# The prologue of a four-layer sequence kernel: load order, load semaphores and the place of the modulation

### Which function is being tuned?

```python
def layer0(x, c, ...):                       # selective scan (512 channels, 16 states)
    shift, scale, gate = split(silu(c) @ W_ada + b_ada, 3)
    h = layernorm(x) * gamma + beta
    h = h * (1 + scale) + shift
    h = h[:, perm]                           # gather of the sequence by an index
    return x + gate * mamba(h)[:, inv_perm]  # conv of 4 taps, scan, silu gate
def layer1(x, emb, src_mask, ...):           # softmax attention, 16 heads, additive mask
    ...
    scale, shift = split(silu(emb) @ emb_w + emb_b, 2)
    return x + silu(layernorm(y) * (1 + scale) + shift) @ out_w + out_b
def layer2(x, c, ...): ...                   # as layer 0, without the gather
def layer3(x, emb, src_mask, ...): ...       # linear attention, masked keys, modulated as layer 1
x = layer0(x, c); x = layer1(x, c, m1); x = layer2(x, c); x = layer3(x, c, m3)
```

### What was edited?

- SyncE asks for the five blocks of modulation weights first, each with a semaphore of its own, and the three bias tiles between them. After them come the projection weights, then the output and attention weights, on two more semaphores.
- ScalarE issues eight small loads (`c`, the column table, rows, index, masks) on one semaphore, and then the load of the first `x`, at the very start.
- VectorE makes masks, split rows, taps, the one-hot matrix, diagonals and `a_neg` first, waits for the mask stores, clears two tiles, and only then adds the modulation biases and makes `coef`.
- SyncE stores taps, rows and masks after it has issued the loads, and the gates last.
- ScalarE's wait for the stored gates moves from the start of the groups to the first load of gates. TensorE waits for the projection weights before the groups, and for the other weights at the first output part.
- The taps of the second scan layer are staged in `k4` instead of `u`, as `u` holds modulation weights.
- The rest of the diff re-wraps lines of the table of places, with the same numbers.

```diff
-        loaded = sem("loaded")
+        small_in = sem("small_inputs_in")
+        bias_in = sem("modulation_bias_in")
+        mod_in = [sem(f"modulation_weight{k}_in") for k in range(5)]
+        loaded = [sem("weights0_in"), sem("other_weights_in")]
...
-        taps_stage = [taps, u]
+        taps_stage = [taps, k4[:].rearrange("p a b -> p (a b)").rearrange("p (k t) -> p k t", k=len(ON_PE))]
...
         def load_for_back(act, l, g):
+            if g == 0:
+                act.wait_ge(gates_out, 32)
...
-            if l == 0:
+            if l == 0 and g:
                 load_x(act, g)
...
+            if (l, g) == (0, 0):
+                pe.wait_ge(loaded[1], total_loads[1])
             pe.wait_ge(sc[l].of("yg3"), sc[l].upto(g, "yg3"))
...
-        DVE_READY = 12
+        DVE_READY = 5
+        SMALLS = 16 * 8
...
         def _(sp):
-            n = 0
-            loads = [(c_raw, ...), (cols[:, :], a["cols"]), (row_stage, a["rows"])]
...
-            for dst, src in loads:
-                sp.dma_start(dst, src).then_inc(loaded, 16)
...
-            sp.wait_ge(p_dve, 5)
...
-            sp.wait_ge(gates_out, 32)
-            sp.wait_ge(p_dve, 10)
...
+            for k in range(5):
+                sp.dma_start(w_mod[k][:, :, :], ...).then_inc(mod_in[k], 16)
+                if k < 3:
+                    w = 1024 if k < 2 else 512
+                    sp.dma_start(mod_bias[k]..., ...).then_inc(bias_in, 16)
+            loads = [[], []]
             for l in range(2):
+                loads[l] += [(w_in[l][:, :, :], ...), (w_xp[l][:, :, :], ...), (w_dt[l][0:DTR, :], ...), ...]
+            loads[1] += [(w_out[l][:, :, :], ...) for l in range(2)]
+            loads[1] += [(w_att[w][:, :, :], ...) for w in w_att]
+            for part in range(2):
+                for dst, src in loads[part]:
+                    sp.dma_start(dst, src).then_inc(loaded[part], 16)
+                total_loads.append(16 * len(loads[part]))
             sp.wait_ge(p_taps, 1)
             for l in range(2):
                 sp.dma_start(taps_dram[l], taps_stage[l][:, 0:len(ON_PE), :]).then_inc(taps_out, 16)
             sp.wait_ge(p_rows, 1)
             for k, part in enumerate((rows_hi, rows_lo)):
                 sp.dma_start(rows_dram[k], part.bitcast(F32)).then_inc(rows_out, 16)
+            sp.wait_ge(p_dve, 3)
+            sp.dma_start(mask_dram[0], mask_hi.bitcast(F32)).then_inc(masks_out, 16)
+            sp.dma_start(mask_dram[1], mb[0:B, :].bitcast(F32)).then_inc(masks_out, 16)
+            sp.dma_start(kmask_dram, key_rows).then_inc(masks_out, 16)
             sp.wait_ge(rows_out, 32)
             sp.dma_start(rows[0:2, :, :].bitcast(F32), rows_dram).then_inc(rows_in, 16)
+            sp.wait_ge(p_mod, 5)
+            for l in range(2):
...
+                sp.dma_start(gates_dram[l], src[0:B, at0:at0 + D]).then_inc(gates_out, 16)
+            sp.wait_ge(gates_out, 32)
             sp.wait_ge(taps_out, 32)
             all_iterations(sp, "sp")
...
         def _(act):
-            act.wait_ge(loaded, total_loads[0])
+            smalls = [(c_raw, ...), (cols[:, :], a["cols"]), (row_stage, a["rows"]), (idx_i, ...),
+                      (amask[:, :, :], ...), (kmask_col[:, :, :], ...), (mask_rows, ...), (key_rows_i, ...)]
+            for dst, src in smalls:
+                act.dma_start(dst, src).then_inc(small_in, 16)
+            load_x(act, 0)
+            act.wait_ge(small_in, SMALLS)
             nc.scalar.activation(c_act, c_raw, ACT.Silu).then_inc(p_act, 1)
...
             act.wait_ge(p_dve, DVE_READY)
-            act.wait_ge(gates_out, 32)
             act.wait_ge(taps_out, 32)
...
                 if k >= 3:
-                    pe.wait_ge(p_dve, k - 2)
+                    pe.wait_ge(p_mod, k - 2)
+                pe.wait_ge(mod_in[k], 16)
...
             pe.wait_ge(rows_in, 16)
+            pe.wait_ge(loaded[0], total_loads[0])
             all_iterations(pe, "pe")
...
         def _(dve):
-            dve.wait_ge(loaded, total_loads[0])
+            dve.wait_ge(p_pool, pool_steps[0])
+            dve.wait_ge(small_in, SMALLS)
+            # masks, key rows, kvalid, rows_hi/rows_lo, mask split, iota    (moved here)
+            # taps of both layers -> p_taps, onehot, extra, diag_d, a_neg  (moved here)
+            dve.wait_ge(masks_out, 48)
+            nc.vector.memset(mb[:, :].bitcast(F32), 0.0)
+            nc.vector.memset(small[:, :], 0.0)
+            dve.wait_ge(bias_in, 48)
             for k in range(5):
                 dve.wait_ge(p_pe, k + 1)
...
-                                        ALU.add).then_inc(p_dve, 1)
+                                        ALU.add).then_inc(p_mod, 1)
             dve.wait_ge(p_pe, 6)
             # modT, 1 + scale, coef                                        (as before)
...
             for k in range(AHEAD + 1):
-                nc.vector.memset(da[k][:, :, :, 0:1], 0.0)
-            dve.wait_ge(masks_out, 48)
-            nc.vector.memset(mb[:, :].bitcast(F32), 0.0)
-            nc.vector.memset(small[:, :], 0.0).then_inc(p_dve, 1)
+                ins = nc.vector.memset(da[k][:, :, :, 0:1], 0.0)
+            ins.then_inc(p_dve, 1)
             dve.wait_ge(p_dve, DVE_READY)
             all_iterations(dve, "dve")
```

More of the change, by code:

```diff
@@ L217 @@
         "attn_a": {
[3 rows of a table removed]
-            "act": [1.433, 1.767, 1.933, 3.6, 4.35, 4.6, 4.85, 6.6, 10.267, 10.433, 10.6, 10.767, 10.933, 12.6,
-                   13.35, 13.6, 13.85, 15.575, 15.65, 15.725, 15.875, 15.95, 16.025, 16.3, 16.5, 16.7, 16.9,
-                   17.433, 17.767, 18.6, 19.6],
[3 rows of a table added]
+            "act": [1.433, 1.767, 1.933, 3.6, 4.35, 4.6, 4.85, 6.6, 10.267, 10.433, 10.6, 10.767, 10.933,
+                    12.6, 13.35, 13.6, 13.85, 15.575, 15.65, 15.725, 15.875, 15.95, 16.025, 16.3, 16.5,
+                    16.7, 16.9, 17.433, 17.767, 18.6, 19.6],
             "dve": [0.777, 0.888, 7.11, 7.22, 8.165, 8.391, 8.452, 8.513, 8.574, 8.635, 8.695, 8.756, 8.817,
-                   8.878, 8.939, 9.132, 9.198, 9.264, 9.553, 9.777, 18.464, 18.598, 18.732, 18.866, 21.066,
-                   21.132],
+                    8.878, 8.939, 9.132, 9.198, 9.264, 9.553, 9.777, 18.464, 18.598, 18.732, 18.866, 21.066,
+                    21.132],
             "pool": [1.883, 19.3, 21.217],
@@ L280 @@
         "attn_b": {
[3 rows of a table removed]
-            "act": [-50, 0.033, 0.067, 1.433, 1.767, 3.6, 4.433, 4.767, 9.35, 9.6, 9.725, 9.85, 12.225, 12.35,
-                   12.475, 12.6, 12.725, 12.85, 12.975, 13.6, 15.575, 15.65, 15.725, 15.8, 15.875, 15.95,
-                   16.025, 16.267, 17.35, 17.6, 17.85],
[3 rows of a table added]
+            "act": [-50, 0.033, 0.067, 1.433, 1.767, 3.6, 4.433, 4.767, 9.35, 9.6, 9.725, 9.85, 12.225,
+                    12.35, 12.475, 12.6, 12.725, 12.85, 12.975, 13.6, 15.575, 15.65, 15.725, 15.8, 15.875,
+                    15.95, 16.025, 16.267, 17.35, 17.6, 17.85],
             "dve": [-67.333, -34.667, 5.165, 5.498, 5.665, 5.832, 6.165, 6.553, 6.777, 7.082, 7.165, 7.248,
-                   7.665, 8.165, 8.498, 8.665, 9.082, 9.165, 9.248, 9.553, 17.464, 17.598, 17.732, 17.866,
-                   20.047, 20.141],
+                    7.665, 8.165, 8.498, 8.665, 9.082, 9.165, 9.248, 9.553, 17.464, 17.598, 17.732, 17.866,
+                    20.047, 20.141],
             "pool": [-50, 17.8, 20.217],
@@ L309 @@
             "act": [16.6, 16.767, 16.933, 19.433, 20.9, 23.671, 23.757, 23.843, 24.014, 27.3, 27.5, 27.7],
-            "dve": [16.777, 17.165, 20.094, 20.236, 20.665, 22.165, 23.11, 23.22, 23.665, 24.165, 26.11, 26.464,
-                   26.598, 28.497, 28.665],
+            "dve": [16.777, 17.165, 20.094, 20.236, 20.665, 22.165, 23.11, 23.22, 23.665, 24.165, 26.11,
+                    26.464, 26.598, 28.497, 28.665],
             "pool": [17.45, 26.8, 28.8],
@@ L332 @@
             "pe": [6.8, 7.55, 7.8, 9.5, 9.7, 9.9, 10.3, 10.767, 11.033, 11.5, 11.7, 11.9, 12.1, 12.5, 12.9,
[2 rows of a table removed]
[L335 to L340, removed]
[2 rows of a table added]
+            "act": [6.35, 6.6, 6.85, 8.35, 8.6, 10.433, 10.767, 11.767, 12.656, 12.767, 12.878, 12.989,
+                    13.433, 13.767, 14.6, 15.575, 15.65, 15.8, 15.875, 15.95, 16.025, 16.35, 16.475, 16.6,
+                    16.725, 16.85, 16.975, 17.6, 19.3, 19.7, 19.9],
+            "dve": [5.832, 5.916, 11.414, 11.665, 11.749, 11.832, 11.916, 12.027, 12.055, 12.082, 12.11,
+                    12.137, 12.193, 12.248, 12.275, 12.303, 12.464, 12.598, 12.732, 12.866, 19.11, 19.165,
+                    19.22, 19.275, 21.665, 23.082],
             "pool": [6.3, 19.8, 20.8],
@@ L361 @@
             "dve": [12.165, 12.22, 14.553, 14.777, 15.553, 15.777, 17.165, 18.665, 19.055, 20.665, 23.665,
-                   25.11, 25.22, 29.11, 29.665],
+                    25.11, 25.22, 29.11, 29.665],
             "pool": [12.3, 24.717, 24.883],
@@ L383 @@
```

(197 more changed lines are left out.)

12 lines of the change are left out of this document (7 added, 5 removed), and 30 rows, old and new, of the table PLACES.

### What does the profiler show before the change?

How to read it: one execution, slowest core, us unless ns; L and a number is a source line. 1 busy time by engine, 2 the same in 40 slices (tenths; PEclk the granted TensorE clock), 3 DMA queues, 4 the chain that set the end, 5 groups by cost and what they waited for, 6 DMA issues and landing times.

```text
span 5280.2 us, 54864 instructions
## 1 busy us (share of the span) xinstructions
PE 4393.2 (83%) x16792; PEld 2394.4 (45%) x16792; DVE 4660.1 (88%) x4552; ACT 3299.1 (62%) x5598; POOL 4057.6 (77%) x2840
## 2 busy tenths in 40 slices
PE   3777888888888888888888888888888888888765
PEld 1344444444444444444454444445444444444433
DVE  2894899989999999998999999998999999998573
ACT  2464566666766676776666667676666766666352
POOL 1873787878878887887888788787878888786472
PEclk8787899989999998998999999898999999999777
DMA  4763676766767676776767676675767767675361
GB/s 154 246 223 105 218 239 232 237 224 236 259 220 241 225 244 225 243 245 220 246 222 244 230 246 240 220 247 207 244 230 242 246 228 251 212 246 194 106 227 55
DMA packets 355050, 1164.53 MB, mean 221 GB/s; under 512 B 39347, under 2 KB 79330, under 8 KB 354758
## 3 DMA queue, kind: packets, MB, share of 16 engines
q1 hardware_dynamic: 310598, 1106.42, 61.5%
q10 hardware_dynamic: 44160, 54.60, 3.1%
HBM read 1140.78 MB, written 20.10 MB: 220 GB/s over the span
## 4 chain that ended last, share of the span: by engine, by line
DVE 46%; PE 25%; issue 14%; ACT 7%; DMA 4%; POOL 4%; SPq 1%; ACTq 0%; DVEq 0%; POOLq 0%
DVE hw L1233 24%; DVE ps L1219 11%; PE ps L1471 4%; PE ps L1120 3%; PE ps L892 3%; ACT da L1169 2%; PE ps L1333 2%; PE ps L901 2%; DMA bs<-bc_scratch 2%; DVE mx L1591 2%; POOL hw L1251 2%; PE ps L1498 2%; DVE stats L818 1%; ACT L769 1%; DMA xhat<-in_x 1%
## 5 line engine op out<-in xcount | busy, mean ns | idle before, releaser
L1251 POOL TENSOR_TENSOR hw<-hw,cs 128x1024 f32<-128x1024 f32 x1024 | 2415.7, 2359 | 504.2 <-DVE hw L1233 461.5
L1233 DVE TENSOR_TENSOR_SCAN hw<-da,ps 128x1024 f32<-128x1024 f32 x1024 | 2335.4, 2281 | 24.3 <-PE ps L1120 3.3
L1169 ACT ACTIVATE da<-dt,a_neg 128x510 f32<-128x510 f32 x2048 | 1330.7, 711 | 231.3 <-DVE hw L1233 228.4
L1258 POOL TENSOR_TENSOR hw<-hw 128x512 f32<-128x512 f32 x1024 | 1300.1, 1270 | 69.6
L1219 DVE TENSOR_TENSOR ps<-ps,bs 128x1024 f32<-128x1024 f32 x1024 | 1257.1, 1228 | 69.3 <-DMA bs<-bc_scratch 34.3
L1120 PE MATMUL ps<-hw,ident 128*128 128x512 f32 x2048 | 1140.9, 660 | 62.4 <-POOL hw L1258 61.6
L1120 PEld LDWEIGHTS ps<-hw,ident 128*128 128x128 f32 x2048 | 394.2, 208 | 470.1 <-issue 298.9
L892 PE MATMUL ps<-hT,w_in 128*128 128x512 f32 x1024 | 520.7, 639 | 92.7 <-DVE dt L1080 56.6
L1566 ACT ACTIVATE pts<-ps 128x512 f32<-128x512 f32 x512 | 278.6, 592 | 342.9 <-PE ps L1498 342.9
L769 ACT ACT_TABLE_LOAD x345 | 442.6, 1283 | 6.2
L1471 PE MATMUL ps<-k,q 32*128 32x256 f32 x2048 | 344.4, 461 | 90.3 <-DVE mx L1591 83.0
(11 more groups left out here) (180 smaller groups left out, 5458.3 us busy)
## 6 DMA issues: line engine op xcount, KB each, us to landing
bs<-bc_scratch SPq DMA_DIRECT2D x1024, 512.0 KB, 4.9
cs<-bc_scratch SPq DMA_DIRECT2D x1024, 512.0 KB, 3.7
taps<-taps_scratch SPq DMA_DIRECT2D x32, 512.0 KB, 7.2
xhat<-in_x ACTq DMA_DIRECT2D x16, 512.0 KB, 5.0
gate<-gates_scratch ACTq DMA_DIRECT2D x64, 128.0 KB, 5.6
x_b<-in_x ACTq DMA_DIRECT2D x16, 512.0 KB, 10.6
x_scratch<-x_b ACTq DMA_DIRECT2D x16, 512.0 KB, 3.3
x_c<-x_scratch ACTq DMA_DIRECT2D x16, 512.0 KB, 6.0
```

Of the source, the lines that this page charges most:

```text
L1169: ins = nc.scalar.activation(da[q % (AHEAD + 1)][:, k, :, 1:S], dt_[:, c, :].rearrange("p (b s) -> p b s", b=GB)[:, :, 1:S], ACT.Exp, scal ...
L1233: nc.vector.tensor_tensor_scan(tile[:, :, :].rearrange("p n t -> p (n t)"), da[s % (AHEAD + 1)][:, :, :, :].rearrange("p n b s -> p (n b s)"),
L1251: nc.gpsimd.tensor_tensor(tile[:, :, :], tile[:, :, :], cs[s % C_RING][:, :, :], ALU.mult)\
L1258: nc.gpsimd.tensor_tensor(tile[:, 0, :], tile[:, 0, :], tile[:, 1, :], ALU.add)\
```

### What were the times without the change?

| what | value |
|---|---|
| median of three executions | 5300.58 us (5304.56, 5294.7, 5300.58) |
| span of the profiled execution, first to last instruction | 5280.2 us |
| VectorE busy | 4660.1 us (88%) |
| TensorE busy | 4393.2 us (83%) |
| GpSimd busy | 4057.6 us (77%) |
| ScalarE busy | 3299.1 us (62%) |
| mean granted TensorE clock | 0.916 of full speed |
| first statistics of x on VectorE | 82.30 us from the start |

### What was expected?

The prediction took the prologue chain before the first statistics as what the change moves: 44.5 + 1 + 9 + 5.8 = 60.3 us against 82.30, 22 us earlier. Likeliest 5279 us, between 5266 and 5288; chance of faster 0.90.

### Did it help?

The kernel needs nearly the same time, 0.36% less.

The changed kernel takes 5281.03 us (median of 20 executions, 5265.48 to 5293.61) against 5300.6 us (median of 20, 5283.99 to 5327.07). The ratio is 0.9964, 95% interval 0.9954 to 0.9974: 19 us less, between 14 and 24.

What follows compares the result with a forecast made beforehand.

Steps and rivals of the forecast that it cites:

- VectorE would wait for the stored masks: Prologue: VectorE adds no modulation bias before the masks are stored; with three PSUM banks TensorE does only three of five blocks.
- the stores would land behind all weights: Mask stores, on the same queue behind all weights and the taps, were put as landed at 44.5 us.
- the end of the weights: Load queue in the prologue: about the same bytes as before, so the weights end at 40 to 41 us.
- the stores at 3.6 more: Same queue after the weights: the taps' store takes 3.6 us more, with masks landed at 44.5 us.
- One us to the first freed bank: VectorE after the mask wait: three bias adds free the PSUM banks, about 1 us to the first.
- Nine us for the last two blocks: TensorE modulation: the two blocks left start on an idle engine at granted clock 0.50 and take 9 us.
- A tail of 5.8 to the statistics: End of prologue: from the last modulation matmul to a_neg takes 5.8 us, as before the change.
- Sum 60.3: Start of the statistics: 44.5 + 1 + 9 + 5.8 = 60.3 us against 82.30, 22 us earlier.
- the gain to be what the start moves by: From the start of the statistics to the end the program is unchanged, so the 22 us earlier start is the gain.
- the scans take the head start back: Long scan part: run differences and granted clock shifts take back the head start, 5300 us; chance of same time 0.08.
- The upside case: Prologue: masks sooner, all five blocks unblocked from about 15 us, chain near 40, giving 5258 us; no chance of its own.

### Why was the prediction right?

**The main cause.** The first group starts 21.5 us earlier (first statistics at 60.78 us against 82.30) and the time falls by 19 us (14 to 24). The work behind that start is the same. What the kernel lost was serial prologue work: before, it waited for the last of all loads (39.79 us), then ran modulation, tables, a store of the taps and a load of x one after the other. With all other parts of the change kept and only one common wait for all loads put back, the statistics start at 69.6 us. So of the move of the start about 12.7 us come from tables, stores and x running beside other work, and about 8.8 us from semaphores that let work begin under the loads, with the loads in the order that this needs; no run parts the order from the semaphores. The time of that kernel bears the 12.7 out only in part: it was 4 us faster than before (between 11 faster and 3 slower). x alone moves the start by 2.65 us: asked for late again, the start is 63.43.

**The chain was forecast term by term.** VectorE would wait for the stored masks before any bias is added, and the stores would land behind all weights, at 44.5 us. Measured: 44.87. The two parts of that term were less exact than their sum: the end of the weights was put at 40 to 41 us and the stores at 3.6 more. The changed kernel's trace does not show the weights' end, but with one common wait put back the last weight load landed at 42.4 us; if it did so here too, the stores added 2.5 us, and the sum came close because two errors cancel, which is luck. One us to the first freed bank, TensorE again at 45.5: measured 45.87. Nine us for the last two blocks, as TensorE would come out of a pause at half clock: measured 9.06, with a granted clock of 0.50 (the 1.2 GHz level) for 30 to 50 us. A tail of 5.8 to the statistics: measured 5.85. Sum 60.3, measured 60.78. With the mask wait moved behind the modulation, the same five blocks ran through in 19.98 us, and the start came at 46.52, 14.3 us earlier. So this wait is what held the change at 21.5 us.

**The shift arrives at the end, all of it or nearly.** The forecast took the gain to be what the start moves by, as the program behind it is unchanged. This was the less certain step: the two profiled executions differ by only 0.8 us in span. Over 20 executions each, 19.6 us of the 21.5 show in the medians. With the mask wait behind the modulation the start is 35.8 us earlier than before and the time 32 us less (23 to 42); with the modulation ahead of the tables 31.3 us gave 28 (20 to 37); with the start held back by 74.0 us, by making a table 71 times over, the time was 73 us more (62 to 84). One kernel falls out, the one with a common wait for all loads: 12.7 us early, it was faster by 4 us (between 11 faster and 3 slower), just short of its shift. Scatter is the simplest reading, as the kernel held back by 74 us shows no clear share taken back, but the times of the kernel that falls out were not taken again, so this stays open. Nor is the whole shift shown to the microsecond: nine tenths of it would lie in the intervals of the other four as well.

**The two side cases.** The forecast that the scans take the head start back (5300 us) did not come true. The upside case was 5258 us, 42 under before, with a chain near 40 us if all five blocks were unblocked. With the mask wait moved behind the modulation, 5260.46 us look close, but the kernel before was faster too when it was timed beside it (5296.32), and by the ratio the gain is 32 us (23 to 42). The mechanism fell short of the forecast as well: coef was ready at 40.2 us, yet the masks landed only at 46.1, and the start had to wait for them. That case had looked at the modulation only, and not at the stores that stay behind the weights.

**Why the masks landed so late.** The mask stores were issued at 37.0 to 38.2 us and landed 7 us later; before, with an empty queue, the same stores took 1.5 to 1.6 us. With the loads already done and only the two stores of the taps ahead of them, issued 2.6 us earlier, they took 1.6 to 1.8 us, so it was the weights that held them up. The Trainium skill, DMA: Bandwidth & Descriptors, section Queues, rings and completion order, says that each DMA engine consumes the descriptors of a ring in order. By that rule a small store behind megabytes of weights waits for them, and the trace agrees (7 us against 1.5 to 1.6).

### What carries over to other kernels?

Split semaphores pay only as far as no engine on the way waits for something late: after a prologue is opened up, look at each wait in each engine's program order, and move those whose result is wanted last to the end. One wait for three stores of 32 KB cost 14.3 us here. Against one common wait for all loads, separate semaphores moved the start by 8.8 us with this wait in its early place and by 23.1 us with it at the end. Price such a change by where the first real work starts in the trace, and its time by many executions, since 20 us in 5300 are less than the spread of one kernel's own executions (28 us after, 43 us before).

### What did the runs show of the hardware?

- The eight small loads (0.4 MB), on a queue of their own since 0.8 us, landed at 13.39 us, 8.8 us after the last of them was issued, while the other queue moved weights. The load of x on the same queue took 12.8 us to land; asked for alone, at 59.51 us, it was there 3.9 us later. A second queue did not spare them the bulk of the first.
- The same instructions took from 5265.48 to 5293.61 us in 20 executions, with mean granted clocks between 0.908 and 0.915; the longest (5293.61) had 0.908, the shortest (5265.48) 0.912.
